# Second attention pass of a fused attention and resampling kernel: two blocks of columns handled together

### What is the reference?

```python
x = x + _L0_conv_ref(_gn(x), Wa, ba, Wb, bb, Wv, bv)     # attention
x = x + _L1_conv_ref(_gn(x), bias, up_filter, down_filter)  # up, bend, down

def _L0_conv_ref(x, Wa, ba, Wb, bb, Wv, bv):     # x: (8, 512, 128, 128), 8 heads of 64
    A = jnp.einsum('mi,bhis->bhms', Wa, xh) + ba[:, None]
    Bm = jnp.einsum('ni,bhis->bhns', Wb, xh) + bb[:, None]
    V = jnp.einsum('ni,bhis->bhns', Wv, xh) + bv[:, None]
    attn_maps = jax.nn.softmax(Bm, axis=-1)      # over the 16384 places
    attn_vecs = jax.nn.softmax(V, axis=2)        # over the 64 channels of a head
    G = jnp.einsum('bhms,bhns->bhmn', A, attn_maps)
    Z = jnp.einsum('bhmn,bhns->bhms', G, attn_vecs)
    return Z.reshape(B, NUM_HEADS * C_M, Hh, Ww)
```

### What was edited?

The steps of odd blocks do nothing, and those of even blocks do both. TensorE's order for blocks k and k+1 becomes: `value` of both, `z` of k-2 and k-1 one behind the other, `subtract_max` of both, `v_t` of k+2 and k+3. The value projections wait for the exponentials of k-2 and k-1 explicitly, since `z` no longer stands ahead of them. ScalarE takes the two exponentials first, then centres k+4, spreads the maxima of k+3, centres k+5 and casts it. VectorE takes both maxima, casts the even block, and then normalises k-2 and k-1. GpSimd's order is unchanged. No operation is added or left out.

```diff
--- before.py
+++ after.py
@@ -702,20 +702,28 @@
                     act.activation(tspr[1][:], tmax[1][:].unsqueeze(3).to_broadcast([P, WB, HPU, HEAD]),
                                    ACT.Copy).then_inc(s_ts[1], 1)
 
+                def exp_value(k):
+                    act.wait_ge(s_v, NBLK * u + k + 1)
+                    act.activation(ev_[k % 2][:, :], v_ps[k % 2], ACT.Exp, bias=bv_col[:, 0:1]).then_inc(s_e, 1)
+
                 def exp_v(k, r, before, after):
-                    par = r % 2
-                    act.wait_ge(s_v, NBLK * u + k + 1)
-                    act.activation(ev_[par][:, :], v_ps[par], ACT.Exp, bias=bv_col[:, 0:1]).then_inc(s_e, 1)
-                    if par == 0:
-                        spread(k + 1)
+
+                    if r % 2:
+                        return
+                    exp_value(k)
                     if k == 0:
+                        spread(1)
                         act.wait_ge(s_vt, NBLK * u + 2)
                         cast(3, 3)
+                    exp_value(k + 1)
                     if after(RING):
                         centre(k + RING, r)
-                        if par:
-                            act.wait_ge(s_vt, NBLK * u + k + 3)
-                            cast(k + RING, r)
+                    if after(3):
+                        spread(k + 3)
+                    if after(RING):
+                        centre(k + RING + 1, r + 1)
+                        act.wait_ge(s_vt, NBLK * u + k + 4)
+                        cast(k + RING + 1, r + 1)
 
                 steps(act, NBLK, RING, exp_b, head=RING)
                 centre(2, 2)
@@ -1023,17 +1031,20 @@
                 return last
 
             def max_v(u, k, r, before, after):
-                par = r % 2
+                if r % 2:
+                    return
                 if before(2):
-                    value_max(u, k, par)
-                if par == 0 and before(1) and after(2):
-                    cast(u, k + 2, (r + 2) % RING)
-                if before(2):
-                    norm_z(u, k - 2, par)
-                if before(4):
-                    block_stats(k - 4)
-                if not after(RING):
-                    early_stats(u, k + RING - NBLK)
+                    for par in range(2):
+                        value_max(u, k + par, par)
+                    if after(2):
+                        cast(u, k + 2, (r + 2) % RING)
+                    for par in range(2):
+                        norm_z(u, k + par - 2, par)
+                        if before(4):
+                            block_stats(k + par - 4)
+                for par in range(2):
+                    if not after(RING):
+                        early_stats(u, k + par + RING - NBLK)
 
             def early_stats(u, step):
 
@@ -1428,19 +1439,33 @@
                     last.then_inc(s_zz, 1)
 
                 def values(k, r, before, after):
-                    par = r % 2
-                    if before(1):
+
+                    if r % 2:
+                        return
+                    if before(2):
+                        pe.wait_ge(s_e, NBLK * u + k - 1)
+                        value(k, r)
+                        if after(2):
+                            pe.wait_ge(s_e, NBLK * u + k)
+                            value(k + 1, r + 1)
+                        if not before(3):
+                            pe.wait_ge(s_g, u + 1)
+                        for par in range(2):
+                            z(k - 2 + par, par)
+                        subtract_max(k, 0)
+                        if not after(2):
+                            value(k + 1, r + 1)
+                    if not before(2):
+                        v_t(2, 0)
+                    subtract_max(k + 1, 1)
+                    if after(2):
                         if before(2):
-                            value(k, r)
-                        else:
-                            pe.wait_ge(s_g, u + 1)
-                        z(k - 1, 1 - par)
-                        subtract_max(k, par)
-                    if after(2):
-                        v_t(k + 2, par)
+                            v_t(k + 2, 0)
+                        v_t(k + 3, 1)
 
                 steps(pe, NBLK, RING, values)
-                z(NBLK - 1, 1)
+                for par in range(2):
+                    z(NBLK - 2 + par, par)
 
             def filters(u, more):
                 def means(o, slot, early):
```

### What does the profiler show before the change?

The page is one execution under the profiler, slowest core; times in us unless marked ns, Lnnn a source line. Parts: engine busy times, 40 slices in busy tenths (PEclk is TensorE's granted clock), DMA queues, the critical chain, the costliest instruction groups (busy, mean ns, idle before and its releaser), DMA issues.

```text
span 1703.5 us, 68282 instructions; the slowest of 8 cores (1691.8 to 1703.5 us)
## 1 busy us (share of the span) xinstructions
PE 1543.4 (91%) x28012; PEld 1194.2 (70%) x28012; DVE 1390.3 (82%) x3312; ACT 1363.3 (80%) x2857; POOL 1240.9 (73%) x2103
## 2 busy tenths in 40 slices
PE   0499989999999999999999998999999999999998
PEld 0265578888856568878776656888886656788887
DVE  5698889888788888888769888898877988788875
ACT  0488888888877978888878897888887798888885
POOL 3187878878657878788737787788765777888884
PEclk9899999999999999999999999999999999999999
DMA  8600025555610014565550001555553000233333
GB/s 253 179 2 2 27 58 157 164 138 156 174 51 2 3 33 129 138 162 152 159 144 6 2 8 57 149 144 164 161 153 89 2 3 2 63 91 94 76 97 81
DMA packets 181865, 158.83 MB, mean 93 GB/s; under 512 B 10932, under 2 KB 150196, under 8 KB 181556
## 3 DMA queue, kind: packets, MB, share of 16 engines
q1 hardware_dynamic: 180160, 154.06, 33.3%
q10 hardware_dynamic: 1396, 0.41, 0.1%
HBM read 71.71 MB, written 33.55 MB: 62 GB/s over the span
## 4 chain that ended last, share of the span: by engine, by line
PE 49%; DVE 23%; ACT 12%; issue 6%; DMA 4%; SPq 4%; POOL 1%; DVEq 0%; POOLq 0%; ACTq 0%
PE ps L1299 48%; DVE yb L299 4%; DMA p<-t 4%; DVE nblk L978 3%; DVE z L1183 3%; SPq L334 3%; DVE xh L1192 2%; ACT yb L770 2%; ACT t L693 2%; ACT pt L743 1%; ACT xn L751 1%; DVE srun L958 1%; DVE nrun L982 1%; ACT t L747 1%; PE ps L1352 1%
## 5 line engine op out<-in xcount | busy, mean ns | idle before, releaser
L299 DVE TENSOR_SCALAR yb<-yb 128x532 f32<-128x532 f32 x512 | 296.1, 578 | 111.1 <-ACT yb L770 110.2
L770 ACT ACTIVATE yb<-ps,bias_b 128x532 f32<-128x532 f32 x512 | 360.4, 706 | 32.3 <-PE ps L1299 30.4
L1299 PEld LDWEIGHTS ps<-dn_t,yb 128*64 128x64 f32 x8192 | 264.9, 137 | 76.9 <-issue 68.7
L1299 PE MATMUL ps<-dn_t,yb 128*64 128x64 f32 (+1 forms) x8192 | 300.0, 226 | 18.4 <-DVE z L1183 18.2
L567 POOL TENSOR_TENSOR t<-pt,t 128x266 f16<-128x266 f32 x360 | 267.5, 748 | 54.1 <-ACT t L747 51.7
L1299 PE MATMUL ps<-up,xn 128*128 128x266 f16 x1536 | 253.3, 276 | 10.4 <-DVE xn L1172 6.1
L1299 PE MATMUL ps<-up_a,t 128*128 128x138 f16 x1920 | 252.8, 222 | 9.0 <-DMA p<-t 8.7
L1299 PE MATMUL ps<-up_b,p 128*128 128x138 f16 x1920 | 252.7, 223 | 0.0
L756 ACT ACTIVATE z<-ps 128x512 f16<-128x512 f32 x256 | 152.1, 594 | 96.4 <-PE ps L1299 93.0
L515 POOL TENSOR_TENSOR xh<-xh,pt 128x512 f32<-128x512 f32 x120 | 184.7, 1540 | 58.2 <-DVE pt L1012 55.2
L495 POOL COPY xn<-xh 128x448 f32<-128x448 f32 x128 | 125.3, 979 | 127.3 <-PE ps L1299 70.3
(11 more groups left out here) (181 smaller groups left out, 3622.3 us busy)
## 6 DMA issues: line engine op xcount, KB each, us to landing
xc<-in_x SPq DMA_DIRECT2D x64, 512.0 KB, 5.0
p<-t SPq DMA_DIRECT2D x240, 133.0 KB, 2.8
xh<-in_x SPq DMA_DIRECT2D x60, 512.0 KB, 6.0
out<-xh SPq DMA_DIRECT2D x60, 512.0 KB, 3.5
t<-t SPq DMA_DIRECT2D x120, 133.0 KB, 2.6
xn<-in_x SPq DMA_DIRECT2D x8, 512.0 KB, 6.1
xh<-in_x SPq DMA_DIRECT2D x8, 256.0 KB, 3.0
out<-xh SPq DMA_DIRECT2D x8, 256.0 KB, 2.5
```

The source lines that it names most:

```text
L299: return nc.vector.tensor_scalar(v, v, CLAMP, -CLAMP, ALU.min, ALU.max)
L770: act.activation(yb[:, i % YRING, :, :], y_ps[i % 2], ACT.Prelu, alpha=SLOPE, bias=bias_b[:, bass.ds(c0 + i, 1)]).then_inc(s_y, 1)
L1299: return nc.tensor.matmul(o, l, r, start=start, stop=stop, skip_group_check=share)
```

### How long did it take before?

| | us |
|---|---|
| median of 3 runs | 1705.62 (1704.34 to 1706.31) |
| the profiled execution | 1705.27, span of its slowest core 1703.5 |
| PE busy | 1543.4 (91%) |
| DVE busy | 1390.3 (82%) |
| ACT busy | 1363.3 (80%) |
| POOL busy | 1240.9 (73%) |

### What did the forecast say?

The prediction took TensorE to set the pace at 4.62 us a pair, and the new order's ScalarE loop to allow 4.57: 0.05 less over some 60 pairs gives 3 us, pass ends another 1, so 1702 us, range 1692 to 1714.

### Did it help?

The edit hardly moved the run time (+0.45%).

The changed kernel takes 1713.01 us (median, 1711.15 to 1715.35) against 1705.43 us of the kernel before (1704.34 to 1707.27): 7.6 us slower, ratio 1.0045 with a 95% interval of 1.0032 to 1.0058.

The account below looks back on a forecast made before the run.

Parts of the forecast that it names:

- TensorE's saving: Middle of the second pass: less filling and draining around one four-tile stretch takes 0.2 us off a pair, 4.62 to 4.42 us.
- ScalarE's room: Middle of the second pass: ScalarE's work, 59.72 / 13.6 = 4.38 us a pair, barely allows TensorE's 4.42 us.
- the same loop: Both maxima behind two normalisations, then ScalarE's spread, centring, cast and exponentials: 4.38 us plus 0.2 us waiting, pair 4.57 us.
- Its own way to a slower kernel: Loops don't close, ScalarE waits for odd maxima, TensorE for ScalarE: pair 4.8 us, 1716 us; slower by over 0.2%: chance 0.32.
- The loop through GpSimd: First z, normalisation, two GpSimd additions, spread of next even maxima: 5.66 us with allowance, so at least 4.5 us a pair.
- The end of a pass: The last z of each pass has one four-tile stretch fewer ahead of it: another 1 us gained in all.

### Why was the prediction wrong?

The forecast was a slightly faster kernel, 1702 us; it became 7.6 us slower (ratio 1.0045, interval 1.0032 to 1.0058). The time lies just inside the stated range of 1692 to 1714 us, but the direction was wrong, and so was the mechanism. The main cause is that ScalarE had no room: its order took 4.60 us a pair before the change, as good as TensorE's 4.62, and takes 4.67 in the new order. TensorE's saving of 0.32 us a pair was therefore not taken, a pair grew by 0.08 us instead, and nothing paid for what the new order costs at both ends of each pass.

- **TensorE's saving.** The prediction took 0.2 us off a pair for one four-tile stretch less. TensorE does a pair in 4.30 us where nothing holds it up, against 4.62 before: 0.32 us. The two z products together take 1.09 us to the next operation, 2 x 0.63 before: 0.17 us, so this term was about right. The prediction left out that the value projections gain too: four products one behind the other take 1.87 us, 2 x 1.01 before. The Trainium skill says in "TensorEngine Tiling (Array Packing)", Key Properties, that changing the tiling mode drains TensorE; the trace agrees, with 0.17 us less for one four-tile stretch less.
- **ScalarE's room: here the sum went wrong.** It was taken from the busy time, 59.72 us in 13.6 pairs, as 4.38 us a pair. But ScalarE's old order needs 4.57 to 4.60 us from an even exponential to the next even when it waits for no other engine, since the cast directly behind the centring that it reads starts 1.27 us or more after it, where an exponential starts after some 1.1. So 0.05 us of a pair was the most that could be won, and not 0.24. The new order keeps that gap and adds a wait for VectorE's maxima, 0.06 us on average, where the prediction had allowed 0.2: a pair averages 4.67 us. The prediction had 4.57, through the same loop, with too small a base. Its own way to a slower kernel, ScalarE waiting for the odd maxima and a pair of 4.8 us, was right in kind, but the wait is the smaller part. With both centrings ahead of the spread, a pair fell to 4.45 us, the second pass by 2.9 us and the time to 0.9997 of the kernel before: that order alone decides whether the pairing loses or breaks even. Most of this gain is the gap behind the centring, which the kernel before has too.
- **The loop through GpSimd.** From the first z through the normalisation, GpSimd's two additions and its spread it was put at 4.5 us a pair or more. It did not bind in the changed kernel. With both centrings ahead of the spread a pair took 4.45 us, and TensorE's weight loads waited for GpSimd's spread 2.8 us in 56, so this bound was about right, if 0.05 us too high, but not the one that came first.
- **The end of a pass.** The prediction gave it 1 us in all as a gain, from one four-tile stretch less ahead of the last z. Measured, the way from the last z to the first filtered image grew by 1.1 us a pass. Two aggregates of group statistics, 0.8 us each, had stood in the steps of two blocks; the pairing puts both ahead of the last two maxima, TensorE waits 1.1 us for the spread of one of these, and GpSimd's additions then hold up the last normalisation. With the aggregates cut to a fifth of their time (they then read one block of 24, so the result is another), a pass took 1.3 us less. Another 0.5 us come behind the last normalisation: VectorE's addition of 128x128 elements to x took 0.38 to 0.41 us in the four passes of one core and takes 0.83 to 0.84 now. Before, it started 0.04 us ahead of an addition of GpSimd to the same tile, or in the last 0.2 us of one; now it starts in the middle of one. No run separates this.
- **The start of a pass.** The prediction left it out. The first z product had filled TensorE's wait for the first spread. Now TensorE's weight loads stand still for 0.63 and 0.29 us, and 17 of 32 passes run their start at half clock (1.2 GHz) instead of 5; at half clock the first four value products take 3.0 us instead of 1.9. With seven products in the gaps, whose results nothing reads, no pass did, and a pass took 0.86 us less. The Trainium skill, "TensorE: Matmul & The Clock Gate", Part 1, says: "the default state is throttled, and activity releases the throttle"; the runs agree, as products without any use kept the clock up. Putting only the first z product back brought 5 of 32 too, but no other gain, since TensorE then waited for ScalarE's cast.

The account for the four passes, in means over the eight cores: the second passes lost 2.7 us each, 10.8 us. At full clock a pass lost 2.2 us, of which 1.0 up to the last z, as much as its twelve pairs in the middle lost, and 1.2 behind it; more passes at half clock make the other 0.5. First passes and filters gave back 1.8 us, for which no run shows a reason. With both centrings ahead of the spread, the gaps filled and the aggregates cut short together a pass took 80.5 us, 1.8 us under the kernel before, and the time was 0.9937 of it (0.9916 to 0.9958). As the short aggregates change the result, this shows where the loss lies and is not a kernel to use. One thing stays open: two comparisons of the same two kernels gave ratios of 1.0045 (1.0032 to 1.0058) and 1.0028 (1.0013 to 1.0042), with 85.0 us a pass in both. The intervals overlap, and whether the difference is more than chance no run shows.

### What carries over to other kernels?

When two engines are close to the same pace, read the second one's cycle from start to start and not from busy time: add up, over one round of its order, the distances between neighbouring starts where it waits for no other engine. The length of a round alone says nothing, as it is the same for every engine of a loop; the sum does, and a gap ahead of an operation that reads its neighbour's result belongs to it (here 4.38 us by busy time, 4.60 by the sum). Pairing steps of a pipeline also pairs everything that hung on single steps, at its end (two aggregates in one step) and at its start (a product that had filled a wait); go through the first and the last round by hand. If the saved engine isn't the limit after the change, mend the order of the next one first.

### What did the hardware show that I had not expected?

- On ScalarE a cast that waits by a semaphore for the centring right ahead of it starts 0.16 to 0.19 us later than an operation that doesn't: 1.27 to 1.30 us from the start of a centring to the cast of it, 1.11 us to an exponential that doesn't read it. Busy time does not hold this gap.
- Two waits of 0.6 and 0.3 us, close behind two that were there before, are enough to bring TensorE's half clock in about half of the passes (17 and 18 of 32, against 5), and seven products of 266 columns in them keep it away in all 32.
- VectorE's addition of 128x128 float32 elements takes 0.38 us when it starts ahead of GpSimd's addition to the same tile (212.30 against 212.34 us), and 0.83 us when it starts in the middle of one (212.52 in 211.91 to 213.11). No run separates the cause.
